# Projection pieces dealt one to a unit of the edge count, and the count table turned by plain transposes

### What does this kernel compute?

```python
K = (x @ Wk + bk).reshape(N, HEADS, DK)
Q = (x @ Wq + bq).reshape(N, HEADS, DK)
V = (x @ Wv + bv).reshape(N, HEADS, DV)
att = jnp.exp(jnp.einsum('ehd,ehd->eh', Q[receivers], K[senders]) / sqrt(DK))
denom = jax.ops.segment_sum(att, receivers, num_segments=N)
att = att / denom[receivers]
msg = att[:, :, None] * V[senders]
agg = jnp.zeros((N, HEADS, DV), dtype=V.dtype).at[receivers].add(msg)
```

### Which lines change?

`GROUPS` now gives two pieces to unit 0, one each to units 1 to 20, and none to the last; before, unit 0 had eight, units 1 to 14 one each, and the last seven none. The work is the same.

The turn uses `pe.transpose`. A batch's ten squares lie four to a PSUM bank, 500 of 512 columns used, so that no square crosses a bank and none is cut. The 1250 columns are then no longer contiguous, and ACT takes a batch with two copies, of 1000 and of 250 columns, each with its own row sum. The two sums lie in a new tile `degs`, and DVE adds them into `c.deg` at the block's end, after ACT's last copy.

```diff
-        GROUPS = [range(0, 8)] + [range(7 + u, 8 + u) for u in range(1, 15)] + [range(0)] * (UC - 15)
+        GROUPS = [range(0, 2)] + [range(1 + u, 2 + u) for u in range(1, UC - 1)] + [range(0)]
...
-            turned = lambda b: c.psf[0:B, b % 2 * 1536:b % 2 * 1536 + N]
-
-            def parts(g):
-
-                a, end = g * B, g * B + B
-                cut = end // 512 * 512
-                return [(a, cut), (cut, end)] if a < cut < end else [(a, end)]
+            turned = lambda b, g: c.ps[0:B, b % 2 * 3 + g // 4, g % 4 * B:g % 4 * B + B]
+            degs = sf("degs", [B, NB, 2], F32)
...
                     for g in range(SH10):
-                        nodes = table[:, g, b * B:b * B + B]
-                        for a, end in parts(g):
-                            mm = pe.matmul(turned(b)[:, a:end], nodes, c.ident[0:B, a - g * B:end - g * B],
-                                           start=True, stop=True, skip_group_check=True)
+                        mm = pe.transpose(turned(b, g), table[:, g, b * B:b * B + B], c.ident[0:B, 0:B])
                     mm.then_inc(s_turn, 1)
...
                     act.wait_ge(s_turn, b + 1)
-                    act.activation(count(b), turned(b).rearrange("p (g n) -> p g n", g=SH10), ACT.Copy,
-                                   accum_out=c.deg[:, b:b + 1]).then_inc(s_out, 1)
+                    most = c.ps[0:B, b % 2 * 3:b % 2 * 3 + 2, 0:4 * B].rearrange("p c (g n) -> p c g n", n=B)
+                    rest = c.ps[0:B, b % 2 * 3 + 2, 0:2 * B].rearrange("p (g n) -> p g n", n=B)
+                    act.activation(count(b)[:, 0:8, :].rearrange("p (c g) n -> p c g n", c=2), most, ACT.Copy,
+                                   accum_out=degs[:, b, 0:1])
+                    act.activation(count(b)[:, 8:10, :], rest, ACT.Copy, accum_out=degs[:, b, 1:2]).then_inc(s_out, 1)
...
                 add(n * full + number * halves(UC - 1) + full, n + number + 1)
+                dve.wait_ge(s_out, NB)
+                dve.tensor_tensor(c.deg[:, :], degs[:, :, 0], degs[:, :, 1], ALU.add)
```

### What does the profiler show before the change?

One profiled execution on the slowest core, in us unless ns is written; L12 is line 12 of the kernel. 1 busy time (PEld: TensorE's weight loads), 2 busy tenths in 40 slices (PEclk: granted clock), 3 DMA queues, 4 the chain that ended last, 5 costly groups with the idle time before them and its releaser, 6 DMA issues. The chain is left out here.

```text
span 2290.8 us, 37077 instructions
## 1 busy us (share of the span) xinstructions
PE 1976.4 (86%) x10909; PEld 1516.6 (66%) x10909; DVE 1355.7 (59%) x1929; ACT 1111.4 (49%) x1759; POOL 643.4 (28%) x470
## 2 busy tenths in 40 slices
PE   5877799679969999999967769999999975999998
PEld 2555444245557777777756358888768855999997
DVE  6574477446147667776700535545433349999996
ACT  2563466121047667776600136666322226767674
POOL 3000200004734335444366067777200004000000
PEclk8998899898989999999999889999999998999999
DMA  2200870113048778888555157776301130000001
GB/s 92 81 1 1 248 248 12 39 60 129 2 154 295 281 246 301 307 299 291 187 143 170 46 152 187 185 190 181 92 28 33 37 165 1 1 1 1 0 0 46
DMA packets 121601, 282.59 MB, mean 123 GB/s; under 512 B 51616, under 2 KB 58778, under 8 KB 111966
## 3 DMA queue, kind: packets, MB, share of 16 engines
q1 hardware_dynamic: 53646, 189.25, 24.1%
q0 software_dynamic: 67792, 91.34, 14.0%
HBM read 242.05 MB, written 53.89 MB: 129 GB/s over the span
## 5 line engine op out<-in xcount | busy, mean ns | idle before, releaser
L2062 PE MATMUL ps<-ft,kw 128*128 128x125 f32 x2880 | 343.8, 280 | 35.9 <-DVE ft L1987 22.8
L2062 PEld LDWEIGHTS ps<-ft,kw 128*128 128x128 f32 x2880 | 332.2, 194 | 49.6 <-DVE ft L1987 29.0
L1146 POOL DMA_INDIRECT xg<-nrows,idx x128 | 211.2, 1650 | 268.3 <-PE ps L1172 239.0
L1464 POOL DMA_INDIRECT pg<-prows,srcI x170 | 210.0, 1235 | 84.2 <-issue 44.1
L1495 PE MATMUL ps<-ehot,msg 125*128 125x125 f32 x1360 | 164.7, 280 | 22.6 <-ACT ehot L1587 14.9
L1495 PEld LDWEIGHTS ps<-ehot,msg 125*128 125x128 f32 x1360 | 159.0, 195 | 36.8 <-issue 25.7
L2011 ACT ACTIVATE ksq<-ksrc,kn 128x750 f32<-128x750 f32 (+2 forms) x144 | 116.6, 813 | 97.4 <-DVE cube L1970 97.4
L1185 PE MATMUL ps<-wh,xh 128*128 128x512 f32 x364 | 151.6, 417 | 6.5 <-DVE xl L1303 4.8
L1931 POOL COPY ksrc<-nT 128x500 f32<-128x500 f32 (+1 forms) x10 | 10.8, 1075 | 489.9 <-SPq L1922 250.5
L1290 DVE TENSOR_TENSOR wgl<-wexp,wh 128x2048 fp32r<-128x2048 f32 x64 | 146.6, 2291 | 0.3 <-issue 0.3
L1230 ACT ACTIVATE wh<-wexp 128x2048 fp32r<-128x2048 f32 x64 | 122.6, 1918 | 44.4 <-PEq L827 44.4
(11 more groups left out here) (293 smaller groups left out, 4263.2 us busy)
## 6 DMA issues: line engine op xcount, KB each, us to landing
wexp<-wexp_d SPq DMA_DIRECT2D x64, 1024.0 KB
wexp<-wexp_d SPq DMA_DIRECT2D x64, 512.0 KB
yrows<-y SPq DMA_DIRECT2D x91, 256.0 KB
yrows<-nought POOLq DMA_DIRECT2D x1, 16384.0 KB, 56.3
attr<-attr_d SPq DMA_DIRECT2D x42, 250.0 KB
kw<-kw_d SPq DMA_DIRECT2D x2, 4608.0 KB
qs<-qk SPq DMA_DIRECT2D x32, 156.2 KB, 6.6
ks<-qk SPq DMA_DIRECT2D x32, 156.2 KB, 7.2
```

The lines of the kernel that those rows point to most:

```text
L1146: pool.indirect_dma_start(xg[:, e % 2, h, :], None, d["nrows"], bass.IndirectOffsetOnAxis(ap=idx[:, 2 * e + h:2 * e + h + 1], axis=0), bou ...
L1464: pool.indirect_dma_start(pg[:, p % 4, t % 2, :], None, d["prows"], bass.IndirectOffsetOnAxis(ap=c.srcI[:, t:t + 1], axis=0)).then_inc(s_g ...
L2062: mm = pe.matmul(out[:, m * B:m * B + B], w[:, k, f, m * P:m * P + P], ft[:, f % RF, a:a + B], start=False, stop=False, skip_group_check=True)
```

### How long did it take before?

| | us |
|---|---|
| median of 3 runs | 2295.25 |
| lowest, highest run | 2295.10, 2302.07 |
| the profiled execution, its own time | 2292.54 |
| its span, first to last instruction | 2290.8 |

### What happened to the run time?

The kernel now needs 1.4% less time.

| | before | after |
|---|---|---|
| median of 6 runs each, us | 2298.27 | 2266.3 |
| lowest, highest run | 2295.10, 2302.07 | 2260.60, 2271.51 |
| ratio, with its 95% interval | | 0.986 (0.9839 to 0.9881) |
| the profiled execution, its own time | 2292.54 | 2264.58 |
| its span | 2290.8 | 2262.9 |

The change is worth 32 us, 1.4% (27 to 37 us by the interval). The forecast was 2264.6 us in a range of 2255 to 2275. One of the seven executions of the kernel with the new turn alone, further down, took 3326.89 us at a granted clock of 0.553; it is left out of that kernel's figures.

A forecast was written before the change was run, and what follows sets the result against it. PE bounds unit 0's pieces and the turn, DVE the count between. Saving 19.4 us up to the count's end and 11.5 in the turn, less 0.3 at the end, gives 30.6: 2295.25 to 2264.6 us, range 2255 to 2275.

The forecast's parts named there:

- first row build sooner: Start of the count: six pieces at 3.43 us leave unit 0, so DVE's first row starts at 59.1 us, 20.6 sooner.
- units 1 to 6, loss: Count: DVE's wider evict costs 0 to 1.9 us over six units, 0.9 taken; PE's longer piece is covered by slack.
- later units, loss: Count, units 15 to 20: value pieces make units 5.9 instead of 5.83 us, 0.3 us in all.
- turn: Table turn: three batches at half clock, then ACT at 1.55 us a batch; 19.1 us against 30.57, 11.5 less.
- end of the block, loss: Block's end: DVE waits for ACT's tenth batch and adds 125x10 numbers, 0.3 us later (bounds 0.2 and 0.5).
- nothing up to there changes: Unit 0: up to the end of piece 1's evict at 56.99 us, all runs as before.
- at most 4.3 us after the first row: Wide units: ACT's `high` ends by then, before DVE's evict comes due at 4.5 us, so DVE does not wait.
- a sign of being wrong: Wide units: the first term is wrong if DVE's evict waits for ACT in units 2 to 6.
- The rival in which transposes stay at 1.2 GHz: Turn: PE-bound all through, 23.1 instead of 19.1 us, total 2268.6 us; chance 0.13.
- PE's reading of its numbers: Count: if not hidden, it costs PE 2.1 us; 2279 us for wide units (chance 0.08), 2291 for all (0.03).
- A float32 transpose is one record and a matmul two: Turn: the rival was two records per transpose, 20 a batch, only 2.5 us won, total 2273.6 us; chance 0.04.
- the slower case: Count: pieces and counts at 1.2 GHz make units PE-bound, 63 us more, total 2328 us; chance 0.02.

The follow-up runs named there:

- kernel with half of the matmuls: The changed kernel with half of the matmuls left out in pieces 2 to 7 (units 1 to 6); ratio 0.9848, median 2265.83 us beside 2299.66.
- kernel with matmuls: The changed kernel with ordinary float32 matmuls in place of the turn's transposes, squares still uncut; ratio 0.9884, median 2273.27 us beside 2295.49.
- DVE's help: In three kernels DVE, not ACT, copied and summed each batch's 250 columns; with only that added to the changed kernel, ratio 0.986, median 2269.5 us.

### Why was the prediction right?

| term, us | forecast | profile after against before |
|---|---|---|
| first row build sooner | 20.6 | 79.69 - 59.86 = 19.8 |
| units 1 to 6, loss | 0.9 | 36.9 - 35.7 = 1.2 |
| later units, loss | 0.3 | 83.2 - 83.0 = 0.2 |
| turn | 11.5 | 30.57 - 17.65 = 12.9 |
| end of the block, loss | 0.3 | 0.47 - 0.27 = 0.2 |
| sum to the next block | 30.6 | 31.1 |

The sum is nearer than its terms, which is in part luck: the start fell 0.8 us short and the turn gained 1.4 more than forecast.

**Pieces moved.** The mechanism held: what DVE waited for is done in PE's idle time. The first term lacks 0.8 us, since "nothing up to there changes" did not hold: the evict of piece 1 came at 56.86 instead of 56.24. PE began with piece 0 at 46.53 instead of 46.29, and in these two pieces the clock rose a microsecond later (granted 0.63 from 50 to 52 us, 0.88 before). Another 0.15 us is a longer gap behind that evict, 2.25 for 2.10. The other kernels with two pieces there and the same reading have their first row between 60.1 and 61.1, so executions differ by as much.

**The wide units.** The size was near, the reason was not. I let half of the wider evict count on DVE, and took the wait for ACT as covered, "at most 4.3 us after the first row" against 4.5. It is the other way round. The kernel with half of the matmuls shows the evict wholly hidden, and the wait that bites, which I had named as a sign of being wrong. My 4.5 us was when DVE's data path comes to the evict. The wait is taken by the queue in order, ahead of the reading of the numbers: in unit 2 the first read begins at 75.87, just after `high` ends at 75.82. So `high` at 3.7 us already costs a tenth of a us while at 3.4 it costs nothing. `high` on ACT in units 1 to 3 (line 470):

```profile
69.12 0.69 ACT L470 ACTIVATE qkhl<-ps,par 128x512 fp32r<-128x512 f32 x1 [8.82 <-PE ps L404]
...
75.13 0.69 ACT L470 ACTIVATE qkhl<-ps,par 128x512 fp32r<-128x512 f32 x1 [0.70 <-PE ps L404]
...
81.30 0.69 ACT L470 ACTIVATE qkhl<-ps,par 128x512 fp32r<-128x512 f32 x1 [1.11 <-PE ps L404]
```

It ends 4.04, 3.71 and 3.88 us after the units' first rows (65.77, 72.11, 78.11), and the units take 6.34, 6.00 and 6.20: the next row follows 2.3 us after `high` in each. The same 2.3 us stand in unit 1 of the kernel with matmuls (4.31 and 6.62) and of the one with a piece to each unit (4.62 and 6.93). So the long units 1 and 3 are late pieces too; unit 1's comes behind unit 0's count, which took 4.89 us at the low clock and not the 4.43 that I had. Unit 6, with 6.38, has 0.4 us more that it has before as well (6.26, where its neighbours take 5.9), as units 10 and 17 have in both kernels; of that I have no cause.

**The turn.** It was mis-sized by 1.4 us, in two terms. ACT's batch is 1.35 us when nothing waits, since the next copy also starts inside the read of the sum, the lower bound (1.37) and not the 1.55 taken. And the clock rose after 4.7 us, so that two batches and not three were turned at 1.2 GHz. From there PE and ACT are level, 1.45 us a batch, where the forecast had ACT alone.

**The clock with transposes.** The rival in which transposes stay at 1.2 GHz fell. The turn after ran 13 us at 1.00 with nothing but transposes on PE, and rose to it after 4.7 us of nothing but transposes; the same rise shows in the turns of the other kernels with transposes, save one that ran at 1.00 from its start. The Trainium skill's sentence ("TensorE: Matmul & The Clock Gate", section "Part 4: PE-mode transpose") that the full clock does not engage for them does not hold for these float32 squares.

**The other rivals.** PE's reading of its numbers stays hidden behind a piece: after, each count of units 1 to 6 begins the moment the piece ends. A float32 transpose is one record and a matmul two, by the kernel with matmuls. The clock in the count, on which the slower case hung, is 1.00 from 65 us on, and only unit 0 ran at half.

**The rest of the program.** The block gained 31.1 us, the profiled execution 28.0. The 3.2 us between are lost in blocks whose instructions are the same: from the experts' first transposes to the sum that follows them it is 511.5 us before and 514.4 after, with PE 477.5 and 478.9 us busy. In the other eleven executions the time from the next block to the end lies between 2055.1 and 2064.2 us (2051.5 before, 2054.7 after), whatever was changed. So I take it for scatter, of which the profiled execution before, the lowest of the thirteen, was on the low side, as its 2.7 to 5.7 us under the medians also say. With one profile of the kernel before this is not shown. Scatter of this size also hides 2 us in a median.

### What carries over to other kernels?

Where one stretch leaves engine A waiting for B and the next leaves B idle, deal the first stretch's work into the second, one item to a unit, up to what B's idle time holds: a second wide piece cost 3.4 us in each unit, a second narrow or value piece next to nothing. Count a wait from when its engine's queue reaches it, not from when its data path would; a wait ahead of scalar reads holds up the reads. And look behind "issue": reading three loop numbers between units cost DVE about 1 us in each, more than any piece that was moved.

### What was not expected of the hardware?

The reads of the loop's numbers run beside DVE's data path: behind issued rows they cost nothing in the late units, and such a unit fell from 5.88 to 4.75 us. And the length of a short stretch on PE hangs on how much of it runs at the low clock: the same 100 transposes with DVE's help took 13.73, 15.67 and 16.37 us in three executions, with none, 4 and 6.3 us of it at 1.2 GHz.
